# A decoder layer on eight cores: rotation by one addition on GpSimd, stores issued by ScalarE, and three of four blocks of x turned by transposing DMAs

## Chip, cores and metric

The kernel runs on the 8 cores of one Trainium2 chip, all at the same program with their own data. The metric is the device time in microseconds (us) of the slowest core; the time before is the median of three runs.

## What is computed

x has shape (2, 2048, 512) in float32. The layer does, in this order: layernorm, self attention with 16 heads of 32 and a rotation of Q and K, layernorm, a small cross term with `ctx_1024` (77 rows) through a GELU, layernorm, and a feed-forward with the signs of the weights, each with a residual addition. What matters here is the beginning of the first part:

```python
xn = (x - mean) / sqrt(var + eps)
Q, K, V = xn @ W_q.T, xn @ W_k.T, xn @ W_v.T        # heads of 32
x_rot = stack([-x[..., 1::2], x[..., ::2]])          # pairs (even, odd)
Q, K = Q * cos + Q_rot * sin, K * cos + K_rot * sin
out = softmax(Q @ K.T / sqrt(32)) @ V @ W_o.T
```

Each core computes K and V for all 2048 rows of its batch and Q for its own 512 rows, and then the attention and the rest of the layer for these 512 rows. To be exact enough with 16-bit factors, an operand is held as two float16 parts: high = round(a), low = a - high, and a product is the sum of three: high*high, low*high, high*low (`SPLITS`).

## The kernel before

It has two blocks of code. `project` (lines 330 to 761) makes Q, K and V; `attend` does attention and what follows it. Between the blocks all engines meet.

**Blocks and jobs.** x is worked on in 4 blocks of 512 rows. A job (`JOBS`) is one of K or Q for one block and 128 even and 128 odd columns: q0 and q1 are K of block 0, q2 and q3 are Q of block 0, q4 and q5 are K of block 1, q6 and q7 of block 2, q8 and q9 of block 3. The even-numbered ones (a = 0) hold the heads of key groups 0 and 1, the odd-numbered ones (a = 1) those of groups 2 and 3. A job has two halves (even columns, odd columns) of 12 matmuls each into a PSUM bank (line 585). After all jobs come 16 value tiles of 12 matmuls (line 599).

**A block of x.** It is loaded into `xin` (two buffers, line 406), its statistics are taken on VectorE (464, 467, 469), GpSimd raises the variance to -0.5 (714), VectorE makes the shift (481), ScalarE normalises (626; VectorE for block 0, 474). TensorE turns it by 16 transposes through the identity matrix (564) into PSUM banks 0 to 3; ScalarE writes the high half of `xT` from there (630) and VectorE the low half (485), 4 operations each per block. The transposes of the next block stand between the job halves of the present one.

**A job's rotation.** ScalarE copies both halves to `raw` (637). VectorE multiplies both PSUM banks by cos (496). GpSimd multiplies `raw` by sin (722), then subtracts and adds (725, 726) in `prod`. ScalarE writes the high half of `pair` (644), VectorE the low half (501). SyncE stores the four pieces in DRAM (`k_scr`, `q_scr`, line 415). `prod` and `pair` have two buffers; PSUM banks 4 to 7 hold two jobs.

**Order.** The order on each engine is written out by hand, an engine waits in its order on semaphores. SyncE's queue holds: x0, identity, wk, tables 0, x1, wq, tables 1, x2, wv, stores of q0 and q1, x3, the stores of q2, tables 2, stores of q3, the queries (12 loads, line 258), and so on; after the stores of q8 it waits until all of a = 0 have landed and loads key groups 0 and 1 (12 loads of 256 KB, line 269), then stores q9, waits until that has landed, and loads the weights wo and wf (394) into `prod`.

**The first maxima.** From value tile 7 on, 24 pairs of score products (295) stand between the value products. They need the queries and key group 0. VectorE takes their maxima (311). After the last value tile `attend` begins (first scores at line 1041).

Of the kernel before, what the change touches and what calls it, by code (L numbers as in the profile page):

```python
# [21 lines left out]
F32 = mybir.dt.float32  # L22
# [11 lines left out]
T = 77  # L34
# [59 lines left out]
T_BANKS = (0, 1, 2, 3)  # L94
# [3 lines left out]

FIRST_MAXIMA = 7
# [230 lines left out]
def project(nc, sb, sem, ps, ident, v_all, mxs, stacks, late, x, w_dram, ident_in, cos_in, sin_in, q_scr, k_scr):  # L330

    x_t = x.rearrange("(n t p) d -> n p t d", t=TB, p=P)
    with ExitStack() as st:
        xin = sb("xin", [P, 2, TB, D], F32, st)
        xT = sb("xT", [P, 2, NBLK, CH, BLK], F16, st)
# [4 lines left out]
        raw = sb("raw", [P, 2, 2, BLK], F32, st)  # L340
        EC, OC, ES, OS = range(4)
# [10 lines left out]
        w_in = [sem(f"w_in{i}", st) for i in range(3)]  # L352
        w_hi, w_lo = sem("w_hi", st), sem("w_lo", st)
# [4 lines left out]
        normed, turned, xhi, xlo = (sem(n, st) for n in ("normed", "turned", "xhi", "xlo"))  # L358
        proj, evac, cos_ok, sin_ok = (sem(n, st) for n in ("proj", "evac", "cos_ok", "sin_ok"))
        re_ok, ro_ok, phi, plo = (sem(n, st) for n in ("re_ok", "ro_ok", "phi", "plo"))  # L360
# [6 lines left out]
        ORDER = [("T", 0, c) for c in range(CH)]  # L367
        for n in range(NBLK):
            halves = [("J", q, e) for q in range(NJ) if JOBS[q][1] == n for e in range(2)]
            ahead = [("T", n + 1, c) for c in range(CH)] if n + 1 < NBLK else []  # L370
            at = {len(halves) - CH + c: [chunk] for c, chunk in enumerate(ahead)}
            for i, half in enumerate(halves):
                ORDER += at.get(i, []) + [half]
# [4 lines left out]

        first_maxima = number["V", FIRST_MAXIMA, 0]
        bank = [(4, 5, 6, 7)[g % 4] if g < first_maxima - 1 else T_BANKS[g % 4] for g in range(len(products))]  # L380

        before = [max((i for i in range(g) if bank[i] == bank[g]), default=None) for g in range(len(products))]

        with nc.Block() as block:
            @block.sync
            def _(sp):
# [9 lines left out]
                def load_tables(n):  # L396

                    if n >= 2:
                        sp.wait_ge(cos_ok, 2 * n)
                        sp.wait_ge(sin_ok, 2 * n)  # L400
# [3 lines left out]
                def load_x(n):  # L404
                    after(sp, turned, CH * (n - 1))
                    sp.dma_start(xin[:, n % 2, :, :], x_t[n]).then_inc(x_in[n], 16)

                def store(q):
                    m, n, a = JOBS[q]
# [23 lines left out]
                for i in range(2):  # L433
                    sp.wait_ge(stored[i], STORES * 2)
# [918 lines left out]
```

## Time and profile before

| | us |
|---|---|
| median of 3 runs | 415.93 (415.57 to 416.64) |
| the profiled execution, its own time | 413.93 |
| its span, first to last instruction, slowest core (core 6) | 412.1 |
| spans of the 8 cores | 405.2 to 412.1 |

The profile is of one execution, on the slowest core; times in it are counted from the start of its span. Busy shares are TensorE 87%, VectorE 72%, ScalarE 52%, GpSimd 69%. These are averages over stages with different limits, so the stages have to be read one by one. In the rows below, PE is TensorE, PEld its weight loads, DVE VectorE, ACT ScalarE, POOL GpSimd, and SPq the instructions with which SyncE issues DMAs.

### The profile page before, as it was taken

The numbers are of one execution on the slowest core, as the hardware profiler recorded it, in microseconds if no ns is written. First come the engines' busy times: TensorE is split into PE (matmuls) and PEld (weight loads), VectorE is DVE, ScalarE is ACT, GpSimd is POOL, SyncE is SP. The second block draws the span as 40 slices with busy tenths as digits, with TensorE's granted clock in tenths as the row PEclk, the third lists the DMA queues.
The fourth block names the chain that finished last, engine by engine and source line by source line (L and its number), as shares of the span: only waits on it lengthen the run. The fifth ranks groups of instructions, "written<-read, shape, count | busy, mean of one in ns | idle before, by whom it ended". The sixth has DMA issues, their size and how long they took to land.

```text
span 412.1 us, 7275 instructions; the slowest of 8 cores (405.2 to 412.1 us)
## 1 busy us (share of the span) xinstructions
PE 359.6 (87%) x2881; PEld 179.0 (43%) x2881; DVE 295.8 (72%) x340; ACT 214.6 (52%) x385; POOL 282.9 (69%) x142
## 2 busy tenths in 40 slices
PE   0899949979499989999999999999979999597973
PEld 0444524434143345554554555555535554243341
DVE  3889566573079917778878899797986855788666
ACT  1565634433102437777666767667644687463030
POOL 1069677869800829998999999999986897735210
PEclk9999977999879999999999999999999999989899
DMA  7962459925997009700380000000000000001001
GB/s 214 305 202 77 153 151 100 210 79 110 124 124 237 18 12 128 201 2 2 50 107 2 0 2 2 2 2 2 0 3 2 2 2 2 2 0 52 0 2 51
DMA packets 16937, 28.14 MB, mean 68 GB/s; under 512 B 1835, under 2 KB 10299, under 8 KB 16264
## 3 DMA queue, kind: packets, MB, share of 16 engines
q1 hardware_dynamic: 16904, 27.68, 32.1%
q8 instruction: 23, 0.38, 0.4%
q14 instruction: 10, 0.08, 0.1%
HBM read 21.35 MB, written 6.29 MB: 67 GB/s over the span
## 4 chain that ended last, share of the span: by engine, by line
PE 40%; DVE 11%; issue 4%; DMA 3%; ACT 3%; POOL 1%; SPq 1%; ACTq 0%; DVEq 0%; POOLq 0%
PE ps L1063 12%; PE ps L1041 10%; PE ps L295 9%; PE ps L1050 4%; DMA ks<-k_scr 3%; DVE rmax L311 3%; PE ps L844 2%; PE ps L1092 1%; DVE y L961 1%; ACT pr L1153 1%; DVE psum_d L1193 1%; DVE rc L1202 1%; ACT od L1131 1%; DVE y L965 1%; DVE xh L937 1%
## 5 line engine op out<-in xcount | busy, mean ns | idle before, releaser
L1281 POOL TENSOR_TENSOR psum_p<-psum_p,pr 128x1024 f32<-128x1024 f32 x69 | 165.0, 2391 | 27.4 <-ACT pr L1153 20.0
L311 DVE TENSOR_REDUCE rmax<-ps 128x2 f32<-128x1024 f32 x128 | 150.1, 1215 | 45.5 <-PE ps L295 45.3
L1153 ACT ACTIVATE pr<-ps 128x512 f32<-128x512 f32 x256 | 139.9, 600 | 69.6 <-PE ps L1041 65.8
L1041 PE MATMUL ps<-qs,ks 97*128 97x256 f16 x512 | 87.0, 275 | 3.0 <-ACT pr L1153 1.7
L295 PE MATMUL ps<-ks,qs 96*128 96x512 f16 x256 | 77.6, 384 | 9.2 <-DMA ks<-k_scr 6.6
L1063 PE MATMUL ps<-pr,v_all 128*32 128x256 f32 x1024 | 72.9, 388 | 2.4 <-ACT od L1131 2.4
L1041 PEld LDWEIGHTS ps<-qs,ks 97*128 97x128 f16 x512 | 44.6, 97 | 56.7 <-issue 14.4
L599 PE MATMUL ps<-wvT,xT 128*128 128x512 f16 x192 | 46.9, 387 | 2.3 <-DVE prod L496 2.3
L585 PE MATMUL ps<-xT,wkT 128*128 128x512 f16 x192 | 46.1, 396 | 0.9 <-DVE xT L485 0.8
L1063 PEld LDWEIGHTS ps<-pr,v_all 128*32 128x32 f32 x1024 | 26.9, 110 | 28.1 <-ACT pr L1153 9.9
L295 PEld LDWEIGHTS ps<-ks,qs 96*128 96x128 f16 x256 | 23.8, 99 | 21.3 <-DVE rmax L311 8.3
L599 PEld LDWEIGHTS ps<-wvT,xT 128*128 128x128 f16 x192 | 19.0, 99 | 26.1 <-issue 4.6
L722 POOL TENSOR_TENSOR prod<-raw,tab 128x1024 f32<-128x1024 f32 x10 | 23.7, 2371 | 8.8 <-issue 8.8
L585 PEld LDWEIGHTS ps<-xT,wkT 128*128 128x128 f16 x192 | 19.0, 101 | 24.3 <-issue 3.8
L564 PE MATMUL ps<-ident,xin 128*128 128x128 f32 x64 | 14.0, 332 | 17.7 <-DVE xin L474 10.9
L649 ACT ACTIVATE v_all<-ps 128x512 f32<-128x512 f32 x16 | 9.2, 594 | 36.0 <-PE ps L599 36.0
L758 POOL TENSOR_SCALAR wfT<-prod 128x2048 f16<-128x2048 f32 x1 | 7.1, 7105 | 24.0 <-DMA prod<-in_wf 24.0
L501 DVE TENSOR_TENSOR pair<-prod,pair 128x1024 f16<-128x1024 f32 x10 | 17.1, 1709 | 8.2 <-ACT pair L644 8.2
L1050 PE MATMUL ps<-pr,ones 128*32 128x256 f32 x296 | 22.7, 379 | 0.0
L725 POOL TENSOR_TENSOR prod<-prod 128x512 f32<-128x512 f32 x10 | 17.9, 1790 | 5.6 <-DVE prod L496 4.9
L714 POOL TENSOR_TENSOR rstd<-var,power 128x4 f32<-128x4 f32 x4 | 6.3, 1582 | 22.2 <-DVE var L469 22.2
L1281 POOL TENSOR_TENSOR psum_p<-pr 128x1024 f32<-128x1024 f32 x8 | 18.9, 2358 | 3.2 <-ACT pr L1153 3.2
(87 smaller groups left out, 363.4 us busy)
## 6 DMA issues: line engine op xcount, KB each, us to landing
ks<-k_scr SPq DMA_DIRECT2D x24, 256.0 KB, 11.1
k_scr<-pair SPq DMA_DIRECT2D x32, 128.0 KB, 2.5
xin<-in_x SPq DMA_DIRECT2D x3, 1024.0 KB, 10.4
qs<-q_scr SPq DMA_DIRECT2D x12, 128.0 KB, 8.8
xin<-in_x SPq DMA_DIRECT2D x4, 256.0 KB, 4.0
v_all<-in_wk SPq DMA_DIRECT2D x1, 1024.0 KB, 8.3
tab<-in_cos SPq DMA_DIRECT2D x4, 256.0 KB, 8.2
tab<-in_sin SPq DMA_DIRECT2D x4, 256.0 KB, 8.6
```

The source lines that it names most:

```text
L295: ins = pe.matmul(self.ring.ps[:, self.ring.bank(use) + i, :], self.stacks.qs[0:SR, f, c * HC + h, use.qt * P:(use.qt + 1) * P], self.stac ...
L311: dve.tensor_reduce(self.rmax[:, use.u % 2, use.h:use.h + 2, use.qt, use.kb], self.ring.slot(use), AX_X, ALU.max).then_inc(self.ring.freed, 1)
L501: dve.tensor_tensor(pair[:, p, 1, :, :], prod[:, p, EC:OC + 1, :], pair[:, p, 0, :, :], ALU.subtract).then_inc(plo, 1)
L585: ins = pe.matmul(ps[:, into, :], wT[m][:, r, c, col:col + P], xT[:, k, n, c, :], start=(c == 0 and i == 0), stop=(c == CH - 1 and i == 2))
L599: ins = pe.matmul(ps[:, into, :], xT[:, r, n, c, t * P:(t + 1) * P], wT[2][:, k, c, :], start=(c == 0 and j == 0), stop=(c == CH - 1 and j ...
L722: pool.tensor_tensor(prod[:, p, ES:OS + 1, :], raw[:, p, :, :], sin, ALU.mult).then_inc(sin_ok, 1)
L725: pool.tensor_tensor(prod[:, p, EC, :], prod[:, p, EC, :], prod[:, p, OS, :], ALU.subtract).then_inc(re_ok, 1)
L1041: ins = pe.matmul(ps[:, sc_bank(s, half), i * QH:(i + 1) * QH], ks[c % 3][:, h, k * P:(k + 1) * P], qs[:, f, c * HC + h, :], start=True, s ...
L1050: ins = pe.matmul(ps[h * DK:(h + 1) * DK, bank, col:col + QH], ones[:, :], p[h], start=start, stop=start, skip_group_check=True, tile_posi ...
L1063: ins = pe.matmul(ps[h * DK:(h + 1) * DK, OV, 0:QH], v_all[:, k, d0:d0 + DK], p[h], start=(k == 0), stop=(k == KT - 1), skip_group_check=T ...
L1153: act.activation(pr[:, s % NP, half, :], ps[:, sc_bank(s, half), :], ACT.Exp, scale=SM_SCALE).then_inc(ex, 1)
L1281: pool.tensor_tensor(acc, first, pr[:, s % NP, :, :].rearrange("p a n -> p (a n)"), ALU.add).then_inc(ps_p, 1)
```

## The change

**Turning.** Block 0 is still turned by TensorE, through two PSUM banks instead of four. For blocks 1 to 3 ScalarE writes the high float16 half of the normalised block, not yet turned, into `split` (two operations of 128x1024), GpSimd the low half (two operations), and two transposing DMAs on SyncE's queue write both halves into `xT`, whose layout is changed to suit. A job of blocks 1 to 3 waits for both. `split` lies in the room of the later `woT`, and there is one of it: the high half of block n is written only when both DMAs of block n - 1 have landed. `xin` has three buffers.

**Rotation.** VectorE multiplies by sin too, one half at a time straight from PSUM, with the sign in the factor (`times_sin`), so that GpSimd does one addition of 128x1024. `raw` and its copies are gone. A bank is free after cos and sin. The jobs now go round all 8 banks.

**Stores** of q and k are issued by ScalarE. **The first two jobs** are worked chunk by chunk over their four halves. **SyncE's order** is new, and so are the orders of VectorE and ScalarE. Of GpSimd's two settings of ones in the key stacks (736), one is now its first work.

```diff
-T_BANKS = (0, 1, 2, 3)
+T_BANKS = (0, 1)
+J_BANKS = (4, 5, 6, 7, 2, 3, 0, 1)
+V_BANKS = (0, 1, 2, 3)
+XB = 3
...
+        xin = sb("xin", [P, XB, TB, D], F32, st)
+        xT = sb("xT", [P, NBLK, 2, TB, CH, P], F16, st)
+        split = late.woT
-        EC, OC, ES, OS = range(4)
+        EC, OC, OS, ES = range(4)
...
+                def turn_block(n):
+                    for half, ok in ((0, split_hi), (1, split_lo)):
+                        sp.wait_ge(ok, 2 * n)
+                        sp.dma_start_transpose(xT[:, n, half, :, :, :].rearrange("p t c q -> p (t c) q"),
+                                               split[:, half, :, :].rearrange("p t d -> p (t d)")).then_inc(xT_in[n], 16)
...
+                def load_keys(c):
+                    sp.wait_ge(stored[0], STORES * NJ // 2)
+                    stacks.load_keys(sp, c)
+
+                first_block()
                 sp.dma_start(ident[:, :], ident_in).then_inc(id_in, 16)
+                load_x(1)
+                first_weights()
+                load_x(2)
+                load_weights(0)
                 load_tables(0)
+                load_x(3)
+                load_weights(2)
+                turn_block(1)
                 load_tables(1)
+                turn_block(2)
                 load_tables(2)
+                turn_block(3)
                 load_tables(3)
+                load_queries()
+                load_keys(0)
                 load_late()
+                load_keys(1)
                 mxs.store(sp, stacks.qs, 0)
...
-                    dve.wait_ge(evac, g + 2)
+                    dve.wait_ge(proj, g + 2)
...
+                def times_sin(q, e):
+                    n, p = JOBS[q][1], q % 2
+                    if e == 0:
+                        after(dve, pair_ok, q - 1)
+                    dve.scalar_tensor_tensor(prod[:, p, (ES, OS)[e], :], ps[:, bank[number["J", q, e]], :], (1.0, -1.0)[e] / WS, tab[:, n % 2, 1, :],
+                                             ALU.mult, ALU.mult).then_inc(sin_ok, 1)
...
                     for c in chunks:
                         pe.wait_ge(w_lo, CH * W_ORDER[m] + c + 1)
+                        if n == 0:
+                            pe.wait_ge(xlo, c + 1)
+                        elif c == 0:
+                            pe.wait_ge(xT_in[n], 32)
...
+                for c in range(CH):
+                    turn(0, c)
+                for c in range(CH):
+                    for _, q, e in FIRST:
+                        job(q, e, range(c, c + 1))
...
+                def split_high(n, h):
+                    act.wait_ge(normed, TB * n + 2 * h + 2)
+                    if h == 0 and n > 1:
+                        act.wait_ge(xT_in[n - 1], 32)
+                    t = slice(2 * h, 2 * h + 2)
+                    act.activation(split[:, 0, t, :], xin[:, n % XB, t, :], ACT.Copy).then_inc(split_hi, 1)
+
+                def store(q, half, e):
+                    m, n, a = JOBS[q]
+                    if e == 0:
+                        act.wait_ge((phi, plo)[half], q + 1)
...
+                    act.dma_start(dst, pair[:, q % 2, half, e, :]).then_inc(stored[q % 2], 16)
...
+                def add(q):
+                    p = q % 2
                     pool.wait_ge(cos_ok, q + 1)
+                    pool.wait_ge(sin_ok, 2 * q + 2)
+                    pool.tensor_tensor(prod[:, p, EC:OC + 1, :], prod[:, p, EC:OC + 1, :], prod[:, p, OS:ES + 1, :], ALU.add).then_inc(pair_ok, 1)
+
+                def split_low(n):
+                    for h in range(2):
+                        pool.wait_ge(split_hi, 2 * (n - 1) + h + 1)
+                        t = slice(2 * h, 2 * h + 2)
+                        pool.tensor_tensor(split[:, 1, t, :], xin[:, n % XB, t, :], split[:, 0, t, :], ALU.subtract).then_inc(split_lo, 1)
+
+                ones(0)
                 inverse_root(0)
                 inverse_root(1)
+                split_low(1)
                 for q in range(NJ):
+                    add(q)
+                    if q in (0, 2):
+                        inverse_root(2 + q // 2)
                     if q in (1, 3):
+                        split_low(2 + q // 2)
+                pool.wait_ge(pair_ok, NJ)
+                ones(1)
                 late.low_weights(pool, prod)
```

The new orders, with "w" for a weight half, "n" for a normalisation, "cos q", "sin q.e" and "low q" for the operations of job q, and "xlow" for the low half of a chunk of block 0:

```text
VectorE, from the first chunks of block 0:
xlow 0, xlow 1, w k0, aggregates and variance 1, stat 2.0, shifts 1, w k1 k2 k3,
stat 2.1 2.2 2.3, xlow 2, w q0 q1, xlow 3, w q2, cos 0, sin 0.0, sin 0.1, variance 2,
w q3, cos 1, stat 3.0 3.1, sin 1.0, sin 1.1, shifts 2, low 0, cos 2, stat 3.2 3.3,
low 1, sin 2.0, sin 2.1, variance 3, cos 3, shifts 3, sin 3.0, sin 3.1, low 2, w v0,
cos 4, sin 4.0, sin 4.1, low 3, cos 5, sin 5.0, sin 5.1, w v1, low 4, cos 6, low 5,
sin 6.0, sin 6.1, w v2, low 6, cos 7, sin 7.0, sin 7.1, cos 8, w v3, sin 8.0, sin 8.1,
low 7, cos 9, sin 9.0, low 8, sin 9.1, low 9

ScalarE, from block 1 on (h = high half of a pair, st q.half.e = a store):
n 1.0 1.1, w q0 q1, n 1.2, split 1.0, n 1.3, w q2, split 1.1, w q3, h 0, st 0.0.0,
n 2.0 2.1 2.2, split 2.0, n 2.3, st 0.0.1, h 1, st 0.1.0, split 2.1, st 0.1.1, 1.0.0,
1.0.1, w v0 v1 v2, st 1.1.0, 1.1.1, h 2, n 3.0 3.1 3.2 3.3, split 3.0, split 3.1,
st 2 (4), h 3, st 3 (4), h 4, st 4.0 (2), h 5, st 4.1 (2), st 5 (4), h 6, w v3,
st 6 (4), h 7, st 7 (4), h 8, st 8 (4), keep 0 to 3, h 9, keep 4, st 9.0.0, keep 5,
st 9.0.1, the two passes over wo, keep 6 to 10, st 9.1 (2), keep 11 to 15
```

## Rows read from the trace of the kernel before

**Rows 1.** Page, span in 40 slices: busy tenths of TensorE.

```profile
PE   0899949979499989999999999999979999597973
```

**Rows 2.** Stages: start:end, length, busy us (instructions) of five engines, clock, DMA share, GB/s.

```profile
42.00:61.00 19.00, 13.54 (x65) 6.83 (x65) 11.88 (x18) 9.28 (x16) 13.17 (x8) 0.88 0.49 145
98.00:113.00 15.00, 9.28 (x43) 3.99 (x41) 1.23 (x1) 3.82 (x7) 13.33 (x2) 0.93 0.98 123
113.00:151.00 38.00, 36.60 (x154) 14.39 (x154) 27.89 (x26) 8.71 (x11) 11.15 (x2) 0.94 0.51 104
151.00:412.00 261.00, 236.61 (x2336) 123.08 (x2336) 202.31 (x223) 157.24 (x297) 197.55 (x99) 0.99 0.14 25
```

**Rows 3.** Waits from 8 to 114 us: who for whom, total, times, longest.

```profile
PE ps L295 <- DMA ks<-k_scr: 5.9, 1, 5.9
```

**Rows 4.** Groups by line and form, 0 to 98 us: count, busy us, mean ns, idle before.

```profile
L722 POOL TENSOR_TENSOR prod<-raw,tab 128x1024 f32<-128x1024 f32 x10 | 23.7, 2371 | 8.8 <-issue 8.8
L725 POOL TENSOR_TENSOR prod<-prod 128x512 f32<-128x512 f32 x10 | 17.9, 1790 | 5.6 <-DVE prod L496 4.9
L726 POOL TENSOR_TENSOR prod<-prod 128x512 f32<-128x512 f32 x10 | 12.7, 1266 | 0.0
L501 DVE TENSOR_TENSOR pair<-prod,pair 128x1024 f16<-128x1024 f32 x9 | 15.9, 1763 | 4.6 <-ACT pair L644 4.6
L496 DVE SCALAR_TENSOR_TENSOR prod<-ps,tab 128x1024 f32<-128x1024 f32 x10 | 12.2, 1216 | 5.8 <-ACT raw L637 5.6 <-DVE pair L501 0.2
L485 DVE TENSOR_TENSOR xT<-ps,xT 128x512 f16<-128x512 f32 x16 | 10.9, 683 | 10.0 <-ACT xT L630 10.0
L644 ACT ACTIVATE pair<-prod 128x1024 f16<-128x1024 f32 x10 | 10.6, 1056 | 12.7 <-POOL prod L726 5.7 <-issue 4.2 <-DMA k_scr<-pair 2.8
L626 ACT ACTIVATE xin<-xin,shift,rstd 128x512 f32<-128x512 f32 x12 | 8.8, 802 | 13.3 <-DVE shift L481 13.3
L714 POOL TENSOR_TENSOR rstd<-var,power 128x4 f32<-128x4 f32 x4 | 6.3, 1582 | 22.2 <-DVE var L469 22.2
L637 ACT ACTIVATE raw<-ps 128x512 f32<-128x512 f32 x20 | 11.6, 587 | 16.8 <-PE ps L585 16.8
L630 ACT ACTIVATE xT<-ps 128x512 f16<-128x512 f32 x16 | 9.2, 588 | 0.2 <-PE ps L564 0.2
L736 POOL MEMSET ks<- 1x8192 f16 x1 | 6.9, 6919 | 0.1
```

**Rows 5.** Order of time, start of the span: start us, us, instruction, idle before.

```profile
11.39 2.19 ACT L620 ACTIVATE wkT<-v_all 128x512 f16<-128x512 f32 x4 [9.39 <-DMA v_all<-in_wk]
19.87 2.18 ACT L620 ACTIVATE wqT<-v_all 128x512 f16<-128x512 f32 x4
26.20 1.21 DVE L496 SCALAR_TENSOR_TENSOR prod<-ps,tab 128x1024 f32<-128x1024 f32 x1
```

**Rows 6.** Order of time, key loads to the attention.

```profile
86.99 1.21 DVE L496 SCALAR_TENSOR_TENSOR prod<-ps,tab 128x1024 f32<-128x1024 f32 x1
88.34 18.94 PE L599 MATMUL ps<-wvT,xT 128*128 128x512 f16 x87 [2.27 <-DVE prod L496]
92.86 2.22 DVE L501 TENSOR_TENSOR pair<-prod,pair 128x1024 f16<-128x1024 f32 x1 [2.10 <-ACT pair L644]
97.91 5.74 SPq L269 DMA_DIRECT2D ks<-k_scr  x12
113.22 1.04 PE L295 MATMUL ps<-ks,qs 96*128 96x512 f16 x2 [5.94 <-DMA ks<-k_scr]
151.83 0.38 PE L1041 MATMUL ps<-qs,ks 97*128 97x256 f16 x2 [1.20 <-POOL ones L1260]
```

**Rows 7.** DMA issues: instructions, KB each, median us from issue to landing.

```profile
k_scr<-pair SPq DMA_DIRECT2D x32, 128.0 KB, 2.5
```

**Rows 8.** Chain of waits, 200 to 220 us: key group 3 loaded.

```profile
201.61 0.34 SPq L269
204.84 12.17 DMA ks<-k_scr
```

More of the change, by code:

```diff
@@ L352, in project @@
         w_in = [sem(f"w_in{i}", st) for i in range(3)]
+        wk_in = [sem(f"wk_in{c}", st) for c in range(CH)]
         w_hi, w_lo = sem("w_hi", st), sem("w_lo", st)
@@ L364, in project @@
         NJ = len(JOBS)
[L367 to L373, printed above, removed]
+        ORDER = [("T", 0, c) for c in range(CH)] + [("J", q, e) for q in range(NJ) for e in range(2)]
         ORDER += [("V", i, 0) for i in range(KT)]
@@ L404, in load_x @@
                 def load_x(n):
[L405 to L409, printed above, removed]
-                    for half, ok in ((0, phi), (1, plo)):
-                        sp.wait_ge(ok, q + 1)
-                        for e in range(2):
-                            row = e * (D // 2) + a * P
-                            dst = (q_scr, k_scr)[m][half, row:row + P, n * BLK:(n + 1) * BLK]
-                            sp.dma_start(dst, pair[:, q % 2, half, e, :]).then_inc(stored[q % 2], 16)
@@ new lines, in _ @@
+                aggregate(0, 2)
+                stat_of(0, 3)
+                aggregate(0, 3)
+                variance(0)
+                normalise_first(0)
+                normalise_first(1)
+                stat_of(1, 0)
+                stat_of(1, 1)
+                normalise_first(2)
+                aggregate(1, 0)
+                normalise_first(3)
+                stat_of(1, 2)
+                stat_of(1, 3)
+                aggregate(1, 1)
+                low(0, 0)
+                low(0, 1)
@@ L509, in _ @@
+                low_weights(1, 0)
+                aggregate(1, 2)
+                aggregate(1, 3)
+                variance(1)
+                stat_of(2, 0)
+                shifts(1)
+                aggregate(2, 0)
+                low_weights(1, 1)
+                low_weights(1, 2)
+                low_weights(1, 3)
+                stat_of(2, 1)
+                stat_of(2, 2)
+                stat_of(2, 3)
+                aggregate(2, 1)
+                low(0, 2)
                 low_weights(0, 0)
@@ L701, in _ @@
                 high_pair(9)
-                for i in range(1, KT):
-                    keep(i)
-                    if i == FIRST_MAXIMA + 2:
-                        late.high_weights(act, prod)
+                keep(4)
+                store(9, 0, 0)
+                keep(5)
+                store(9, 0, 1)
+                late.high_weights(act, prod)
+                keep(6)
+                keep(7)
+                keep(8)
+                keep(9)
+                keep(10)
+                store(9, 1, 0)
@@ L707, in _ @@
+                store(9, 1, 1)
+                keep(11)
+                keep(12)
+                keep(13)
+                keep(14)
+                keep(15)
             @block.gpsimd
```

342 lines of the change are left out of this document (182 added, 160 removed).

## The prediction

> **What bounds the kernel now.** I read the page's slices first, then busy time by stage, then the waits of the first 114 us, then the groups by form, and at last the order of time around the longest wait. The slices show TensorE near full nearly everywhere, with its two thinnest places before the end at the start and at about a quarter of the span [rows 1]. By stage, the attention and what follows (151 to 412 us) is 261 us that no edit touches, and 113 to 151 has TensorE busy for 36.6 of 38 us [rows 2]. So the gain or loss lies ahead of 113 us. There, the thing that ends last is a transfer: TensorE has done its first seven value tiles at 107.3 (88.34 + 18.94) and begins the first maxima only at 113.22, when key group 0 has landed [rows 3, 6]. These loads were issued from 97.91 on, and landed 15.3 us later; key group 3, loaded late with little else in flight, took 15.4 us from its first issue (201.61) to landing (204.84 + 12.17) [rows 6, 8]. They wait for the last store of job q8, whose cos came at 86.99 and whose low half was written by 95.1 (92.86 + 2.22) [rows 6]. The kernel's time up to 113 is therefore: the moment q8's low half is ready, plus about 3 us for its store, plus 15 us for the keys. The other path, through TensorE's products, is 6 us shorter.
>
> **The budgets.** GpSimd loses the sin product, the subtraction and the addition, 23.7 + 17.9 + 12.7 = 54.3 us. It gains 10 additions and 6 low halves, all of 128x1024; I take the 2.37 us of the sin product of that size for each, 37.9 us together [rows 4]. ScalarE loses 20 copies (11.6) and 12 of 16 high halves from PSUM (6.9), and gains 6 operations of 128x1024 at 1.06 (6.3) and 40 issues of stores; SyncE needed 5.74 us for 12 issues, 0.48 each, so 19 us: 7 us more work in all [rows 4, 6]. VectorE loses 12 low halves and gains 20 sin products of 128x512, each 0.68 us: 5.5 us more [rows 4]. TensorE loses 48 transposes. No engine's sum fills the 113 us. The result is decided by the order and by waits, so I walk through it.
>
> **Start.** Before, 2.06 MB (x0, identity, wk) had landed by 11.39 and 4.56 MB by 19.87: 3.4 us per MB [rows 5]. In the new queue x1 lands at 11.4, wk at 14.8, x2 at 18.2, wq at 21.6, the tables at 23.3, x3 at 26.7, wv at 30.1. VectorE waits for x2 before it writes three of the four low halves of wk: statistics to 18.9, the shift to 19.2, weights to 21.3, three statistics to 23.3, then the third chunk's low half at 24.1 and the fourth's at 26.2. TensorE does 12 products in 2.6 us (18.94 for 87 [rows 6]), so the third chunk of q0 and q1 ends at 26.7 and q0 is complete at 28.0. First cos 28.1, against 26.20 before [rows 5]: the start loses 2 us.
>
> **Rotation of the first jobs.** A job now costs VectorE a cos of 1.22, two sin of 0.68, and a low half. That last one is 1.2 alone, but has a mean of 1.76, because it collides with GpSimd; I keep 1.76 [rows 4]. From 28.1: sin 0 done 30.7, cos 1 32.8, sin 1 and its neighbours 35.9, shift of block 2 at 36.1. ScalarE then normalises three quarters (0.80 each) and writes the first part of block 2's split at 38.7 to 39.7, the second at 42.5 to 43.6 behind the high half of q1. GpSimd writes the low part to 46.0, adds q2 to 48.4, and only then takes the root of block 3 (1.58), so VectorE, done with cos 3 at 46.8, waits for it to 50.0 [rows 4].
>
> **Rotation to q8.** From 50.2 on, with each step at the later of its engine's and its data's time: sin 3 51.6, low 2 53.4, cos 4 55.3, sin 4 56.7, low 3 60.2, sin 5 62.8, low 4 65.3, cos 6 66.5, low 5 68.3, sin 6 69.7. The high half of q6 needs the addition (72.2) and ends at 73.4, so low 6 is 75.2. Then sin 7 77.8, cos 8 79.0, sin 8 81.1, low 7 83.2, sin 9 85.1. ScalarE issues the low stores of q7 ahead of q8's high half (85.3), and low 8 is written at 87.1. Two issues and a landing of 2.5 us [rows 7] make 90.1, and 15.3 us for the keys as before make 105.4. Meanwhile TensorE has the last low half of wv at about 80 and seven value tiles by 98.3, so the keys still end last. 113.2 - 105.4 is 7.8 us. The 38 us to the attention are as before, cold clock included: TensorE stands idle ahead of them again.
>
> **The transposing DMAs.** No row shows one. Call X the time that 512 KB take in it. From below, x and the weights came at 3.4 us per MB: 1.7 us. From above, key group loads (1.5 MB in small pieces) took 15.4, or 5.1 us for 512 KB [rows 5, 8]. Adding 2 us of latency, block 1 is ready at 30.1 + 2X + 2. Its use on TensorE starts at about 39. Block 2's first split needs it at 38.7, so nothing is lost up to X = 3.3; I take 3, nearest to the plain loads, with a penalty for turning. With X = 5 block 1 is ready at 42 (+3.3), block 2 at 46.9 + 12 = 59, where ScalarE wants to write block 3's split at 56.7 (+2.2), and 2.3 us of gain are left. For larger X the serial chain rules: block 3 is ready at 43.3 + 6X (two halves for each of three blocks, since `split` is single; 30.1 and the 2 us landings and operations between them make the 43.3). From there q8's products take 5.2, its rotation to the low half 8.5, the store 3 and the keys 15.3, so the keys land at 75.3 + 6X.
>
> On this the Trainium skill speaks against the change in one place: "VectorE: DVE Perf Modes", section "The three transpose paths", has 1309 ns for one 128x128 square turned by the DMA crossbar. By it, were the 16 squares of a half turned one after another, X would be 21 us. In the Trainium skill, "DMA: Bandwidth & Descriptors", section "Latency and other measured facts", an effective 261 GB/s stands, by which X would be 2.0 us and the sum above would stay as it is. No row here shows which holds.
>
> **Other edits.** Setting one row of ones (6.92 us [rows 4]) as GpSimd's first work ends before block 0's variance; if it is late, the first root is late by as much, under 1 us, in the range. The late weights now stand behind key group 0 instead of behind q9's stores and group 1: nobody waited for them, nothing. Key group 1 comes after them and is first needed some steps into the attention: nothing. Moving stores off SyncE removes its blocking waits; what they cost was the order of tables and x3, which is in the walk. Free banks: eight instead of four, so TensorE runs up to four jobs ahead and hardly waits.
>
> **Sum.** Span 412.1 - 7.8 = 404.3; the execution's own time 413.93 - 7.8 = 406.1. The median of the runs is 2.0 above the profiled execution, so 415.9 - 7.8 = 408.1.
>
> **Rivals.**
> A. The forecast: the rotation chain decides, 408.1, own range 403 to 411. For it: the mutual waits of VectorE, ScalarE and GpSimd, at 1.76 for a low half. Chance 0.44.
> B. The waits in the walk mostly vanish, and VectorE's work decides. From 50.2 to low 8 it has 27.3 us with low halves at 1.2: 77.5, keys at 95.8, 17.4 us less: 398.5. For it: GpSimd has 16 us less work, so fewer collisions. Against: the root of block 3 and q6's high half are true dependences. Chance 0.19.
> C. Transposes at the upper row, X near 5: 415.9 - 2.3 = 413.6. The DMA engines also carry loads and stores at the time. Chance 0.16.
> D. The slower side: transposes slow enough that blocks 2 and 3 reach TensorE late. The place is the wait of the first products of q6 and q8; the price is 6 us for each us of X; it decides from 75.3 + 6X = 113.2, X = 6.3, and at X = 8 the keys land at 123.3, 10.1 late, for 426. For it: no row shows a turning transfer, and `split` lets none overlap with the next block's. Against: even the slowest plain loads need 5.1 us. Chance 0.14.
> F. The same mechanism, with the squares of a half turned one after another so that the transfer is ten times a plain load, X = 17: keys at 177, 64 us late, 480. For and against as in D. Chance 0.03. The Trainium skill's figure for one square, above, would lie there.
> E. The change does what it says, and moves nothing: X near 6, where lost and gained time cancel. Chance 0.04.
>
> **Range and chances.** 398 to 418 leaves out F, all of D but its mildest part, and a little beyond B. Differences within 0.3% (1.2 us) can't be told from no change. Faster 0.79, same 0.04, slower 0.17.
>
> **What would show it.** The two DMAs of each block: from the second's issue to the first product of q4, q6 and q8, X + 2 = 5 us. First cos at 28, last of VectorE's idle places near 47 to 50 on the root of block 3. Low half of q8 at 87, keys issued at 90, first maxima at 105, attention at 144. ScalarE's stores at about 0.48 us each. I am wrong if TensorE waits for xT in blocks 2 and 3 for more than a few us, if the keys take a time other than 14 to 15.5, or if VectorE is never idle between 50 and 87.

## The result, and the profile after

The changed kernel takes 412.46 us (median of 4 runs, 409.88 us the fastest) against 415.9 us: the ratio is 0.9894, with a 95% interval of 0.9847 to 0.9941. In some executions, whatever the kernel, the cores of one die show a lower granted clock and longer spans (one of the four here took 447.83 us, with die 0 at 0.83 to 0.87), and the ratios here and the medians of the later table leave these executions out. The two medians lie 3.4 us apart, the ratio stands for 4.4 us (2.5 to 6.4), where 7.8 were forecast. Two later groups of runs gave ratios of 0.9863 (0.9818 to 0.9907) and 0.9887 (0.9824 to 0.9951), which are 5.7 and 4.7 us.

The metric is the slowest core, so the first thing to read is the list of cores. Before:

```profile
core 4: 408.7 us, clock 0.973
...
core 6: 412.1 us, clock 0.970
core 7: 405.2 us, clock 0.973
die 0 (median of its cores): 408.5 us, clock 0.969
die 1 (median of its cores): 409.0 us, clock 0.971
```

and after:

```profile
core 4: 399.5 us, clock 0.982
...
core 6: 404.8 us, clock 0.966
core 7: 410.7 us, clock 0.970
die 0 (median of its cores): 403.3 us, clock 0.976
die 1 (median of its cores): 402.9 us, clock 0.974
```

The reader is to see two things. A typical core became faster by 5 to 6 us. But the cores now lie 11.2 us apart instead of 6.9, and the slowest one gained 1.4 us in this pair of executions.

The way to the first maxima, in order of time, on core 7, the slowest (start us, us, instruction, idle before it):

```profile
20.44 0.70 DVE L469 BATCH_NORM_STATS2 stat<-xin 128x6 f32<-128x512 f32 x1 [2.92 <-DMA xin<-in_x]
...
25.49 3.22 DVE L462 SCALAR_TENSOR_TENSOR wqT<-v_all,wqT 128x512 f16<-128x512 f32 x2
...
31.17 1.21 DVE L503 SCALAR_TENSOR_TENSOR prod<-ps,tab 128x1024 f32<-128x1024 f32 x1
...
49.88 0.16 DVE L488 SCALAR_TENSOR_TENSOR shift<-mv,rstd 128x4 f32<-128x4 f32 x1 [2.17 <-POOL rstd L840]
...
67.04 10.52 PE L655 MATMUL ps<-xT,wkT 128*128 128x512 f16 x48 [3.37 <-DMA xT<-woT]
...
82.24 20.57 PE L671 MATMUL ps<-wvT,xT 128*128 128x512 f16 x87 [4.68 <-DVE wvT L462]
...
89.56 1.23 DVE L516 TENSOR_TENSOR pair<-prod,pair 128x1024 f16<-128x1024 f32 x1 [3.02 <-ACT pair L724]
...
93.24 2.63 SPq L272 DMA_DIRECT2D ks<-k_scr  x6
...
109.97 1.03 PE L298 MATMUL ps<-ks,qs 96*128 96x512 f16 x2 [7.16 <-DMA ks<-k_scr]
...
149.36 0.38 PE L1173 MATMUL ps<-qs,ks 97*128 97x256 f16 x2 [1.19 <-POOL ones L1392]
```

These answer to [rows 5, 6]. The first maxima came at 113.22 and come at 109.97; they still wait for a key transfer. On core 4, the fastest, the same places are earlier:

```profile
66.34 12.21 PE L655 MATMUL ps<-xT,wkT 128*128 128x512 f16 x48 [2.98 <-DMA xT<-woT]
...
86.41 1.23 DVE L516 TENSOR_TENSOR pair<-prod,pair 128x1024 f16<-128x1024 f32 x1 [1.31 <-ACT pair L724]
...
90.12 2.65 SPq L272 DMA_DIRECT2D ks<-k_scr  x6
...
103.26 0.60 PE L298 MATMUL ps<-ks,qs 96*128 96x512 f16 x2 [1.82 <-DMA ks<-k_scr]
```

Of the 6.7 us between the two cores at the first maxima, 3.1 are there when the keys are issued; the rest is the key transfer, 16.7 us on core 7 and 13.1 on core 4. Read off all 8 cores, the milestones are these (median, and the slowest core):

| | forecast | before | after |
|---|---|---|---|
| first cos | 28.1 | 25.3 (26.2) | 29.8 (31.8) |
| key group 0 issued | 90.2 | 96.1 (97.9) | 90.7 (93.2) |
| first maxima | 105.4 | 111.4 (113.2) | 105.2 (110.0) |
| attention begins | 144 | 149.7 (151.8) | 143.1 (149.4) |

The transposing DMAs, in SyncE's queue on core 7:

```profile
27.96 6.74 SPq L416 DMA_TRANSPOSE xT<-woT  x2
...
43.85 6.26 SPq L416 DMA_TRANSPOSE xT<-woT  x2
...
54.93 7.61 SPq L416 DMA_TRANSPOSE xT<-woT  x2
```

and among core 7's DMA issues (instructions, KB each where known, median us from issue to landing):

```profile
k_scr<-pair ACTq DMA_DIRECT2D x32, 128.0 KB, 5.2
...
xT<-woT SPq DMA_TRANSPOSE x6, 6.3
```

On core 7 one holds SyncE's queue for 2.2 to 4.2 us (median 3.4) and lands 5.3 to 8.0 us after its issue; over the eight cores the ends are 1.9 and 5.0, and 4.5 and 8.2. The stores of k land after 5.2 us on core 7, which is the highest of the eight: the cores' medians are 2.9 to 5.2, in the middle 3.8, where before had 1.9 to 2.7 (2.5 in [rows 7]). ScalarE's wait for them (who for whom, total us, times, longest) is 12.4 us on core 7, where the median core of before had 2.8:

```profile
ACT pair L724 <- DMA k_scr<-pair: 12.4, 2, 6.6
```

### The profile page after: what moved, and what is told of

Same layout as the page of the kernel before. It is cut to its first block, busy times and chain, and to the rows that moved or that the text cites. A ratio compares the mean times of both kernels' runs of the same rounds, so it can differ in the third digit from the quotient of the medians.

```text
span 410.7 us, 7098 instructions; the slowest of 8 cores (399.5 to 410.7 us)
## 1 busy us (share of the span) xinstructions
PE 355.0 (86%) x2833; PEld 173.3 (42%) x2833; DVE 302.5 (74%) x348; ACT 205.2 (50%) x359; POOL 268.8 (65%) x128
## 4 chain that ended last, share of the span: by engine, by line
PE 41%; DVE 10%; issue 4%; DMA 3%; ACT 2%; POOL 2%; SPq 0%; DVEq 0%; ACTq 0%; POOLq 0%
PE ps L1195 12%; PE ps L1173 11%; PE ps L298 9%; PE ps L1182 4%; DMA ks<-k_scr 3%; DVE rmax L314 3%; PE ps L976 2%; PE ps L1012 1%; DVE y L1093 1%; POOL psum_p L1413 1%; DVE rc L1334 1%; DVE y L1097 1%; ACT od L1263 1%; DVE xh L1069 1%; PE ps L1224 1%
## 5 line engine op out<-in xcount | busy, mean ns | idle before, releaser
L1413 POOL TENSOR_TENSOR psum_p<-psum_p,pr 128x1024 f32<-128x1024 f32 x69 | 164.7, 2387 | 30.4 <-ACT pr L1285 22.2
L1173 PE MATMUL ps<-qs,ks 97*128 97x256 f16 x512 | 87.9, 277 | 3.0 <-ACT pr L1285 1.7
L298 PE MATMUL ps<-ks,qs 96*128 96x512 f16 x256 | 78.7, 389 | 9.9 <-DMA ks<-k_scr 7.5
L671 PE MATMUL ps<-wvT,xT 128*128 128x512 f16 x192 | 49.1, 400 | 4.7 <-DVE wvT L462 4.7
L655 PE MATMUL ps<-xT,wkT 128*128 128x512 f16 x192 | 44.0, 389 | 5.5 <-DMA xT<-woT 3.4
L846 POOL TENSOR_TENSOR prod<-prod 128x1024 f32<-128x1024 f32 x10 | 28.2, 2816 | 23.4 <-DVE prod L510 23.4
L1195 PEld LDWEIGHTS ps<-pr,v_all 128*32 128x32 f32 x1024 | 26.9, 110 | 28.4 <-ACT pr L1285 9.5
L724 ACT ACTIVATE pair<-prod 128x1024 f16<-128x1024 f32 x10 | 10.5, 1054 | 39.3 <-POOL prod L846 23.6
L516 DVE TENSOR_TENSOR pair<-prod,pair 128x1024 f16<-128x1024 f32 x10 | 16.2, 1624 | 13.1 <-ACT pair L724 13.0
L852 POOL TENSOR_TENSOR woT<-xin,woT 128x1024 f16<-128x1024 f32 x6 | 14.3, 2404 | 7.7 <-ACT woT L710 7.7
L469 DVE BATCH_NORM_STATS2 stat<-xin 128x6 f32<-128x512 f32 x16 | 10.4, 681 | 8.8 <-DMA xin<-in_x 8.8
```

What stands on the lines that cost most here:

```text
L298: ins = pe.matmul(self.ring.ps[:, self.ring.bank(use) + i, :], self.stacks.qs[0:SR, f, c * HC + h, use.qt * P:(use.qt + 1) * P], self.stac ...
L516: dve.tensor_tensor(pair[:, p, 1, :, :], prod[:, p, EC:OC + 1, :], pair[:, p, 0, :, :], ALU.subtract).then_inc(plo, 1)
L655: ins = pe.matmul(ps[:, into, :].rearrange("p (t q) -> p t q", t=TB), wT[m][:, r, c, col:col + P], xT[:, n, k, :, c, :], start=(c == 0 and ...
L671: ins = pe.matmul(ps[:, into, :], xT[:, n, r, t, c, :], wT[2][:, k, c, :], start=(c == 0 and j == 0), stop=(c == CH - 1 and j == 2))
L846: pool.tensor_tensor(prod[:, p, EC:OC + 1, :], prod[:, p, EC:OC + 1, :], prod[:, p, OS:ES + 1, :], ALU.add).then_inc(pair_ok, 1)
L852: pool.tensor_tensor(split[:, 1, t, :], xin[:, n % XB, t, :], split[:, 0, t, :], ALU.subtract).then_inc(split_lo, 1)
```

## The experiments

To compare sizes of 1 to 4 us I use two measures beside the median time. "Typical core" is the median span of all cores, over all timed executions of a kernel, whose granted clock was at least 0.955; it is compared only within one group of runs on one chip. It rests on 11 to 77 core spans, and says nothing of the slowest core, which is the metric. The milestones are medians over the 8 cores of the profiled execution.

| group, kernel | median us (executions) | typical core | keys issued | first maxima |
|---|---|---|---|---|
| 1 before | 417.72 (2) | 408.9 | | |
| 1 changed (c1_after) | 412.07 (4) | 403.9 | 91.3 | 106.4 |
| 1 rotation alone (c1_rot) | none | 412.8 | 99.8 | 115.2 |
| 1 transposes doubled (c1_double) | 423.62 (2) | 412.6 | 99.4 | 114.7 |
| 1 statistics of x2 later (c1_order) | 410.78 (2) | 402.5 | 89.1 | 103.5 |
| 2 before | 417.60 (1) | 409.8 | | |
| 2 changed (c2_after) | 410.36 (5) | 405.3 | 90.5 | 105.3 |
| 2 keys in two parts (c2_keys) | 408.10 (5) | 402.8 | | 106.7 |
| 2 third pair buffer (c2_pair3) | 408.00 (2) | 403.4 | 90.4 | 106.0 |
| 2 all three (c2_best) | 406.81 (4) | 401.1 | | 102.1 |
| 3 before | 417.27 (6) | 409.3 | | |
| 3 changed (c3_after) | 412.82 (6) | 404.1 | 90.0 | 104.7 |
| 3 start as before (c3_start) | 411.86 (5) | 405.6 | 91.5 | 107.2 |
| 3 rotation and stores (c3_rotact) | 421.04 (7) | 411.6 | 98.0 | 113.8 |
| 3 start, keys, buffer (c3_best2) | 411.40 (2) | 401.9 | | 104.2 |

One execution of the kernel before in group 2 is too few to compare medians with it.

**The changed kernel again (c1_after, c2_after, c3_after).** No edit.

> The changed kernel once more, to stand beside the three others on one chip. Theory A (the chain of the rotation, q8's low half, its store and the key loads decides on every core, and the gain is 5 to 7 us on a typical core, of which the slowest core shows less): first maxima near 105 on most cores, median time 3 to 7 us below the kernel before. Rival B (the gain is only 2 to 3 us, as the slowest core of the first profile shows, and the other cores were lucky): most cores at 108 to 110, time within 3 us of before.

> The changed kernel again, as the base for the three others on their chip: 411 to 413 us, first maxima between 103 and 110 depending on the core.

> The changed kernel, as the base for the three others on their chip: first cos at 28 to 32, undisturbed cores at a median span of 404 to 405 us.

The typical core gained 5.0, 4.5 and 5.2 us in the three groups, with first maxima at a median of 104.7 to 106.4. Theory A holds at its lower edge, and B falls: the other cores of the first profile weren't lucky. The slowest core at the first maxima was at 108.7, 109.1 and 106.5, which is 2.3, 3.8 and 1.8 us behind the median. And where all four cores of a die had a clock of 0.95 or more, the largest and the smallest of their spans lay 4.2 us apart before and 3.8 after in group 1, 5.4 and 5.2 in group 2, 4.3 and 4.1 in group 3 (medians over executions). So the wide spread of the first profile is not what the change does to the cores in general.

**The rotation alone (c1_rot).** On the kernel before:

```diff
-                    pool.tensor_tensor(prod[:, p, ES:OS + 1, :], raw[:, p, :, :], sin, ALU.mult)
-                    pool.tensor_tensor(prod[:, p, EC, :], prod[:, p, EC, :], prod[:, p, OS, :], ALU.subtract)
-                    pool.tensor_tensor(prod[:, p, OC, :], prod[:, p, OC, :], prod[:, p, ES, :], ALU.add)
+                    pool.tensor_tensor(prod[:, p, EC:OC + 1, :], prod[:, p, EC:OC + 1, :], prod[:, p, OS:ES + 1, :], ALU.add)
...
                 times_cos(q)
+                times_sin(q, 0)
+                times_sin(q, 1)
```

> The kernel before with the new rotation alone: sin on VectorE from PSUM, one addition on GpSimd, no copies to raw; turning by TensorE, stores by SyncE, four job banks, order otherwise as before. Theory A (GpSimd's three operations per job were the slow link, and the new rotation brings most of the gain): q8's low half 3 to 6 us earlier than before, time 3 to 6 us below before. Rival B (VectorE, which then carries the sin products and all 16 low halves of the turning, becomes the bound, and the new turning is what makes the rotation pay): q8's low half no earlier, time within 1 us of before or up to 5 us above.

It lost 3.9 us on the typical core. The groups of VectorE up to 100 us on core 3, where one should look at the mean of the low half of a pair, second number after the bar:

```profile
L507 DVE TENSOR_TENSOR pair<-prod,pair 128x1024 f16<-128x1024 f32 x10 | 19.4, 1945 | 3.0 <-ACT pair L665 3.0
L501 DVE SCALAR_TENSOR_TENSOR prod<-ps,tab 128x512 f32<-128x512 f32 x20 | 12.8, 680 | 0.0
...
L484 DVE TENSOR_TENSOR xT<-ps,xT 128x512 f16<-128x512 f32 x16 | 10.9, 684 | 7.2 <-ACT xT L659 7.2
```

and in order of time, a job of block 2 on VectorE:

```profile
69.87 1.21 DVE L495 SCALAR_TENSOR_TENSOR prod<-ps,tab 128x1024 f32<-128x1024 f32 x1
71.00 1.27 DVE L501 SCALAR_TENSOR_TENSOR prod<-ps,tab 128x512 f32<-128x512 f32 x2
72.20 0.68 DVE L484 TENSOR_TENSOR xT<-ps,xT 128x512 f16<-128x512 f32 x1
72.80 3.06 DVE L507 TENSOR_TENSOR pair<-prod,pair 128x1024 f16<-128x1024 f32 x1
75.78 0.68 DVE L484 TENSOR_TENSOR xT<-ps,xT 128x512 f16<-128x512 f32 x1
```

VectorE has no idle time in this job. From 26 to 96 us it is busy for 57.9 us on this core, where before had 46.5. The 16 low halves of the turning still cost it 10.9 us, the sin products add 12.8, and a low half of a pair that meets GpSimd's single long addition takes 3.06 us, where it takes 1.2 alone. Rival B holds in its numbers: relieving GpSimd of 30 us buys nothing by itself, it loads VectorE. That VectorE alone bounds the stage is argued from these rows; it still waited for 3.0 and 7.2 us in the groups above.

**Rotation and stores (c3_rotact).** The same, with the stores issued by ScalarE, and SyncE's queue then free to load x3, tables, queries and keys:

```diff
+                def store(q, half):
+                    act.wait_ge((phi, plo)[half], q + 1)
+                    for e in range(2):
...
+                        act.dma_start(dst, pair[:, q % 2, half, e, :]).then_inc(stored[q % 2], 16)
```

> The kernel before with two parts of the change: the new rotation, and the stores issued by ScalarE with SyncE's loads no longer behind them; turning still by TensorE, four job banks. The rotation alone had made the typical core 3.9 us slower. Theory A (the loss of the rotation alone lies on VectorE, whose order holds 16 low halves of the turning beside 20 sin products, so only the DMA turning pays for it): still 2 to 5 us slower than before. Rival B (the loss came from SyncE's blocking stores, which held back x3 and the tables): equal to before or up to 4 us faster, with x3's statistics earlier.

The ratio to before is 1.0072 (1.0015 to 1.0129), the typical core 2.3 us slower. By the two losses, 3.9 and 2.3, each against before in its own group, the stores' move gives back some 1.6 us. Theory A's number came true. What makes the new rotation pay is therefore among the parts that both runs leave out: the DMA turning, which takes 12 low halves off VectorE and 48 transposes off TensorE, the eight job banks, the third buffer of x, and the new orders. The turning is the likeliest of them, but no run has it without the others. That the turning alone, with the old rotation, would do as much was not tried.

**The transposes doubled (c1_double).** A second transposing DMA ahead of each (for block 3 of the high half only), and all waits raised to cover it:

```diff
+                        if n < 3 or half == 0:
...
+                            sp.dma_start_transpose(spare, split[:, half, :, :].rearrange("p t d -> p (t d)")).then_inc(xT_in[n], 16)
...
-                            pe.wait_ge(xT_in[n], 32)
+                            pe.wait_ge(xT_in[n], 64 if n < 3 else 48)
```

> The changed kernel with every transposing DMA preceded by a second one of the same size into free room, for blocks 1 and 2, and for the high half of block 3; jobs and the next split wait for both. Theory A (a transposing DMA costs some 3.3 us of SyncE's queue, and block 3 is late by only 2 to 4 us now, so further microseconds go straight into the wait for xT): wait for xT at q8 grows to 10 us or more, first maxima later by 8 to 15 us, time above the changed kernel by as much. Rival B (the rotation chain has slack behind the transposes, since q8's rotation starts 8 us after its products): under 3 us.

8.7 us slower on the typical core than the changed kernel (only 11 of 32 core spans have the clock for this measure), and the first maxima come 8.3 us later. Waits of core 1 from 8 to 116 us:

```profile
PE ps L659 <- DMA xT<-woT: 13.8, 3, 6.6
...
ACT woT L714 <- DMA xT<-woT: 8.9, 2, 4.6
```

Both waits of the serial chain show: TensorE for the turned block (13.8 us in three blocks; 3.1 on the same core of the first profile, none in c1_after), and ScalarE for the one `split` buffer. Theory A holds in the time and in the maxima, but the wait at q8 did not reach its 10 us: the longest single wait was 6.9 us, and core 5 had none, with ScalarE waiting 7.5 us there for `split`. As for the forecast's 75.3 + 6X, five of the six transfers were doubled here; X is 3.3 us by the queue time and 3.9 by the landings (worked out further below), so 75.3 + 11X gives 111.6 to 118.2 for the first maxima, and 114.7 were measured.

**Statistics of x2 later (c1_order).**

```diff
-                stat_of(2, 0)
                 shifts(1)
-                aggregate(2, 0)
                 low_weights(1, 1)
                 low_weights(1, 2)
                 low_weights(1, 3)
+                stat_of(2, 0)
+                aggregate(2, 0)
```

> The changed kernel with VectorE's statistics of the first quarter of x2 moved behind the low halves of wk, so that these no longer wait for x2. Theory A (the late start, first cos at 28.4 to 31.8 against a forecast of 28.1, comes from this wait and is carried through to the keys): first cos 1.5 to 2.5 us earlier, keys issued 1 to 2 us earlier, time 1 to 2 us lower than the changed kernel. Rival B (later waits, on the root of block 3 and on landed stores, absorb it): first cos earlier, keys issued at the same time, time the same within 0.5 us.

First cos 28.4 instead of 30.4, keys issued 2.2 us earlier, typical core 1.4 us lower: theory A, with about two thirds of it reaching the end. On cores 2 and 3 of the profiled execution it did not show: there block 1's transposing DMAs took 8.0 and 8.8 us of SyncE's queue where the other six had 5.2 to 6.9, ScalarE waited 5.0 us for `split`, the low half of q1 came at 44.7 instead of 39.5 to 40.8, and TensorE waited 7.1 and 7.2 us for block 3, so that these cores had their first maxima at 110.7 and 111.0. One late transfer is handed down the single `split` buffer to the end.

**Start as before (c3_start).** wk ahead of x1, x2 behind the tables, and VectorE's order to suit:

```diff
+                first_weights()
                 load_x(1)
-                first_weights()
-                load_x(2)
                 load_weights(0)
                 load_tables(0)
+                load_x(2)
```

> The changed kernel with the start as in the kernel before: wk ahead of x1, wq and the tables ahead of x2, and VectorE's order to suit (all of block 0 first, statistics of x1 between its low halves, those of x2 after the first job). Theory A (the start loses 4 to 5 us against the kernel before, not the 2 us of the forecast, and hands them on to the keys): first cos at 25 to 27, keys issued 2 to 4 us earlier, typical core 2 to 4 us below the changed kernel. Rival B (x1 is then late for block 1's split and its transposes, and x2 for block 2's, so that the wait moves there): first cos earlier, but TensorE waits for xT in block 1 or 2, and the keys are issued no earlier.

First cos only 0.7 us earlier, the low half of q0 2 us later, keys issued 1.5 us later, typical core 1.5 us slower by 22 of 56 core spans. The slowest core does not show the loss: the ratio to before is 0.9852 (0.9793 to 0.9912), against 0.9887 (0.9824 to 0.9951) for the changed kernel. So theory A falls, and whether this start is worse for the metric is open. Neither theory had the place of the delay. VectorE on core 6:

```profile
23.58 1.29 DVE L462 SCALAR_TENSOR_TENSOR wqT<-v_all,wqT 128x512 f16<-128x512 f32 x2 [2.10 <-ACT wqT L686]
26.97 1.50 DVE L462 SCALAR_TENSOR_TENSOR wqT<-v_all,wqT 128x512 f16<-128x512 f32 x1 [2.10 <-ACT wqT L686]
28.39 1.21 DVE L503 SCALAR_TENSOR_TENSOR prod<-ps,tab 128x1024 f32<-128x1024 f32 x1
```

VectorE has block 0's low halves early, and then stands before the high halves of wq, which ScalarE's order places between the normalisation and the split of block 1. My edit put those waits in front of the first cos, and the statistics of x2 behind it. Whether an order of ScalarE exists that wins the start back is open.

**Keys in two parts (c2_keys).** The first 1536 columns of key group 0 are loaded when q6 is stored, the last 512 when q8 is:

```diff
                 load_queries()
-                load_keys(0)
+                for i, full in EARLY_A:
+                    sp.wait_ge(stored[i], full)
+                stacks.load_keys_part(sp, slice(0, S - BLK), stacks.early_in)
+                for i, full in STORED_A:
+                    sp.wait_ge(stored[i], full)
+                stacks.load_keys_part(sp, slice(S - BLK, S), stacks.ks_in[0])
```

> The changed kernel with key group 0 loaded in two parts: the columns of blocks 0 to 2 once q6 is stored, only those of block 3 once q8 is stored. Theory A (the 13 to 17 us from q8's store to landed keys end last; TensorE's value tiles are done 2 to 7 us ahead): after q8's store only some 4 to 5 us, so TensorE's products decide; first maxima 2 to 7 us earlier, at 101 to 103 on most cores, and the time 3 to 6 us below the changed kernel. Rival B (the part loaded early takes the DMA engines from the stores of q7 and q8 and from the queries, so that q8 lands later by as much): ScalarE waits longer for landed stores, keys issued 3 us or more later, time within 1 us of the changed kernel.

The typical core gained 2.5 us, less than A's 3 to 6 and more than B's 1, and the two theories divide the cores. On core 0 the early part was issued at 81.25, as SyncE's queue shows, and TensorE, in the second extract, found its keys there:

```profile
62.94 7.33 SPq L261 DMA_DIRECT2D qs<-q_scr  x12
81.25 15.55 SPq L272 DMA_DIRECT2D ks<-k_scr  x12
```

```profile
80.94 20.73 PE L687 MATMUL ps<-wvT,xT 128*128 128x512 f16 x87 [7.21 <-DVE wvT L477]
101.50 0.60 PE L306 MATMUL ps<-ks,qs 96*128 96x512 f16 x2
```

The maxima follow the seventh value tile without a wait for a DMA, as A has it. On core 5 the queries were issued at 69.85, 7 us later than on core 0, and the stores of q6 landed behind them, so the "early" part left only at 90.19, and the first maxima came at 109.6, as B has it. Four of the eight cores went each way (first maxima at 101.5 to 105.1, and at 108.2 to 110.0), so that the median of the first maxima in this one execution is no earlier (106.7), though the spans over all executions are shorter.

**Third pair buffer (c2_pair3).**

```diff
+        third = late.wfT[:, :, :].rearrange("p (h e) n -> p h e n", h=2)
...
-                    after(act, stored[p], STORES * (q // 2))
+                    after(act, stored[q % 3], STORES * (q // 3))
```

> The changed kernel with a third buffer for the halves of q and k (in the room of wfT), so that ScalarE's high half of a job waits for the stores of three jobs ago instead of two. Theory A (the stores now land late, 5 us instead of 2.5, because the query loads and transposes share the engines, and ScalarE waits 3 to 15 us for them): the waits for landed stores go to nearly none, q8's low half 1 to 3 us earlier, the time 1 to 2.5 us lower. Rival B (these waits lie beside TensorE's and VectorE's own lateness): q8's low half at the same time, time the same within 0.5 us.

ScalarE's waits for landed stores are gone on all cores (9.4 us per core before). The typical core is 1.9 us lower, within A's range; but the keys were issued at the same time, 90.4 against 90.5, as B said. So the gain isn't explained by the chain I named, and with milestones of one execution I can't say where it lies.

**All three (c2_best)**, and **start, keys and buffer (c3_best2)**:

> The three edits together: key group 0 in two parts, third buffer, and statistics of x2 behind the low halves of wk. Theory A: the gains of start and buffer reach TensorE's path as well, since the low halves of wv come earlier; first maxima at 99 to 102, time 5 to 8 us below the changed kernel. Rival B (TensorE's wait for the turned block 3 and for the last of wv caps it): no better than the split keys alone.

> The changed kernel with the start as in the kernel before, key group 0 in two parts and a third pair buffer. Theory A: the three gains add up in part, first maxima at 97 to 101, typical core 6 to 8 us below the changed kernel. Rival B: TensorE's products and waits for xT cap it at the 4 us of the combination already run.

c2_best is 4.2 us below the changed kernel on the typical core, short of A's 5 to 8, and 8.7 below the kernel before. Its four executions in the table took 404.4 to 408.4 us, the five of the changed kernel 407.2 to 412.7: the best kernel of this study. The three edits gained 2.5, 1.9 and (in group 1) 1.4 us one by one, so together they bring less than their sum. Core 2:

```profile
63.45 12.21 PE L676 MATMUL ps<-xT,wkT 128*128 128x512 f16 x48 [2.55 <-DMA xT<-woT]
78.63 20.41 PE L693 MATMUL ps<-wvT,xT 128*128 128x512 f16 x87 [2.98 <-DVE wvT L483]
99.48 0.60 PE L306 MATMUL ps<-ks,qs 96*128 96x512 f16 x2 [0.44 <-DMA ks<-k_scr]
```

On this core TensorE has next to no wait left for the keys; its remaining ones are for the turned block and for wv's low halves. It is the best case but one: core 6 has no wait for the keys, and the other six have 1.8 to 6.3 us, so on most cores a key transfer still ends last. Here the early part left between 81.8 and 86.7 on all cores, where two edits, buffer and start, stand beside that of c2_keys. In c3_best2, which has the buffer but not that start, it left at 84.6 to 87.4 on all cores, which speaks for the buffer. c3_best2 is 2.2 below the changed kernel on the typical core, with first maxima at 104.2: theory A's 6 to 8 us and 97 to 101 were missed, and B's 4 us were not reached either. That the other start lost 1.5 us on the same measure would fit.

## Why the prediction was right, and where its size was off

The sign and the whole range of 398 to 418 us were right, and the mechanism was that of rival A: the rotation chain, q8's store and the key transfer decide. But 412.46 lies above A's own range of 403 to 411, nearer to C's 413.6, and only the milestones tell the two apart: C needed block 1 late for TensorE and `split` late for ScalarE in block 3, and keys landing 5.5 us later. No core of the first profile waited for a turned block before block 3, one waited for `split`, for 0.6 us, and the first maxima came at the forecast's time. The size was not right: 7.8 forecast, 3.4 measured (4.4 by the ratio), and 5.7 and 4.7 in the repeated groups, whose intervals all leave out 7.8.

**The sum: the failing step.** The walk gave absolute times, 90.2 for the keys' issue and 105.4 for the first maxima. The median of the cores has 90.7 and 105.2. But I subtracted 105.4 from 113.2, which is the slowest of the eight cores of before, already 1.8 us behind their median of 111.4. A walk with undisturbed durations is a typical core; against the typical core of before it gives 6.0 us, and the three groups measured 4.5 to 5.2.

Of the rest a part lies where the prediction had nothing. The first maxima came 6.2 us earlier on the median core and the attention began 6.6 us earlier, but the stretch from there to the end, which no edit touches, took 260.3 us on the median core after and 258.7 before. The cores of the other profiles with a clock of 0.95 or more have medians of 260.0 to 260.5 there, those of c1_rot and c3_rotact included, and the kernel before was profiled once; so whether the change costs these 1.6 us or that one profile is low stays open.

The slowest core of the first profile was 4.8 us behind the median at the first maxima, where that of before was 1.8 behind, and this made the first pair look worse for the metric than the change is. The repeats do not have it: the slowest core lay 1.8 to 3.8 behind, spans within a die lay no further apart than before, and the metric gained about what the typical core gained.

**The start** lost 4.5 us against the median of before, not 2. The first cos is 1.7 us later than forecast. c1_order shows that the wait for x2 ahead of wk's low halves is 2.0 of the 4.5 and reaches the end with 1.4. I had counted this wait, with x2 landed at 18.2; on core 7 VectorE got it at 20.44. In the other groups the changed kernel's first cos was at 29.7 and 29.8, so against those the 28.4 of c1_order is 1.3. A further part is a collision: two low halves of wq took 3.22 us beside GpSimd's low halves of block 1 instead of 1.4, which the walk had at the undisturbed duration.

**The rotation chain** came out well in total, in part by luck. From the first cos to the start of q8's low half the walk has 57.2 us, and so have the medians of the cores, 29.8 to 87.0. The wait of VectorE on the root of block 3, forecast to end at 50.0, ended at 49.9 on core 7. q8's low half was begun at 85.3 in the forecast, at 86.4 on core 4 and 89.6 on core 7. But its terms miss both ways. An addition on GpSimd took 2.82 us in the mean of core 7, not 2.37; its root took 1.02, not 1.58; a low half of a pair took 1.62, not 1.76. And the wait for landed stores is missing: I priced a landing at 2.5 us and let no high half wait for it. It was 3.8 on the middle core, and the waits 9 us on the median core. Taking them away in c2_pair3 came with a typical core 1.9 us lower, but not with an earlier issue of the keys.

**The transposing DMAs.** X = 3 was the choice between 1.7 and 5.1; per DMA SyncE's queue was held for 2.2 to 4.2 us, median 3.4 on core 7, and 3.3 over the eight cores. What the walk used is the time from a block's first issue to the landing of both, 2X + 2: that was 9.9, 7.8 and 11.6 us for blocks 1, 2 and 3 (medians of the cores), so X was 4.0, 2.9 and 4.8 there, 3.9 in the mean. Block 3 was ready at 66.9 us on core 7, where 43.3 + 6X has 61.3. The choice of 3 was too low, and the sum was spared because block 3's products were not what q8's low half waited for: that it landed late shows only as the wait named next. TensorE's wait for block 3, forecast at next to nothing for X = 3, was 1.7 to 3.9 us in the first profile; that it costs little, as it lies beside the rotation chain of q7, is argued. From the second DMA's issue to q8's first product the forecast had X + 2 = 5 us; on core 7 it was 7.7. The price of 6 us per us of X came out in size only, no closer: doubling gave 114.7 where it says 111.6 to 118.2. The Trainium skill's 1309 ns for one square ("VectorE: DVE Perf Modes", "The three transpose paths") would by an estimate be 21 us for 16 squares one after another; every DMA of the trace landed within 8.2 us, so rival F is out. The Trainium skill's 261 GB/s ("DMA: Bandwidth & Descriptors", "Latency and other measured facts") gives an estimate of 2.0 us for 512 KB, below the 3.4 us for which the trace shows the queue held, which would be 154 GB/s.

**The keys** took 12.2 to 16.9 us from issue to use on different cores of the first profile and the three groups, 15.3 forecast. The prediction named a time other than 14 to 15.5 as a sign of being wrong, and on single cores this sign appeared. About half of core 7's lateness is here, and nothing in the runs says why its transfer was slow.

**Other edits at nothing** held: the row of ones ended at 7.80, ahead of block 0's variance at 8.70; the late weights and key group 1 kept nobody waiting whom the chain passes.

## What to carry to other kernels

Subtract like from like: a walk with undisturbed durations gives the time of a median core, and is to be compared with the median core of before, not with the slowest. One profile of each kernel can't tell whether the slowest core falls further behind; here the first one said so and three more did not bear it out. Work taken off a busy engine pays only if its new engine has the room at that place: the rotation alone cost 3.9 us, and paid only together with the other edits. When a transfer is what ends last, load the part of it that is ready early; that was worth 2.5 us here, on the cores where that part could leave in time.

## What the runs showed of the hardware

On core 7 a transposing DMA of 512 KB from SBUF to SBUF held the queue that issues it for 2.2 to 4.2 us (3.4 median), where one plain DMA of the same queue took 0.3 to 1.2, and landed after 5.3 to 8.0 us; the next DMA in the queue was issued only after it. A VectorE operation on SBUF of 1.2 us took up to 3.06 us when it met a GpSimd addition of 128x1024; on core 7 of the changed kernel a cos product from PSUM kept its 1.22 us beside such an addition. And stores from ScalarE's queue landed after 2.9 to 5.2 us (medians of the eight cores) instead of 1.9 to 2.7, while SyncE's queue issued transposes and query loads.
